# A four-stage kernel (recurrence, routed experts, attention, gated feed-forward): list padding split anew over three queues, context products one tile later, TensorE fillers moved

**Profile.** One profiled execution on the slowest core, in us unless ns is written; L12 is line 12 of the kernel. 1 busy time (PEld: TensorE's weight loads), 2 busy tenths in 40 slices (PEclk: granted clock), 3 DMA queues, 4 the chain that ended last, 5 costly groups with the idle time before them and its releaser, 6 DMA issues. The chain is left out here.

```text
span 444.1 us, 10389 instructions
## 1 busy us (share of the span) xinstructions
PE 397.6 (90%) x2765; PEld 323.8 (73%) x2765; DVE 334.0 (75%) x1334; ACT 245.1 (55%) x987; POOL 211.1 (48%) x239
## 2 busy tenths in 40 slices
PE   6799999999998786899999991698899999999985
PEld 2586677676764385899999991476778888887863
DVE  6657777777756483688777762589999999999973
ACT  2323333333331353555556662677798888877675
POOL 2012634444446542576555552123457677666530
PEclk9769998989999999999999996579999999999999
DMA  7799940001011432352222215100000000000000
GB/s 247 180 409 411 387 124 26 30 26 32 19 37 42 108 85 74 78 164 76 73 73 73 69 40 155 54 1 2 0 3 7 8 7 12 10 7 13 9 12 24
DMA packets 25714, 35.61 MB, mean 80 GB/s; under 512 B 4548, under 2 KB 18474, under 8 KB 25402
## 3 DMA queue, kind: packets, MB, share of 16 engines
q1 hardware_dynamic: 21242, 26.31, 18.4%
q0 software_dynamic: 3312, 7.21, 5.0%
q10 hardware_dynamic: 1104, 1.45, 1.0%
HBM read 25.53 MB, written 9.42 MB: 79 GB/s over the span
## 5 line engine op out<-in xcount | busy, mean ns | idle before, releaser
L826 PE MATMUL bank<-ident,wx 128*128 128x128 f32 x608 | 79.7, 279 | 17.2 <-ACT wx L631 12.3
L826 PEld LDWEIGHTS bank<-ident,wx 128*128 128x128 f32 x608 | 70.7, 144 | 30.0 <-issue 16.4
L539 ACT ACTIVATE rT<-bank,wbuf 128x128 f32<-128x128 f32 x220 | 62.9, 368 | 52.3 <-PE bank L691 52.3
L423 POOL DMA_INDIRECT said<-tiles_a,rows_y x55 | 59.0, 1072 | 53.2 <-DVE rows_y L1136 35.4
L691 PE MATMUL bank<-lower,onesb 128*128 128x512 bf16 x192 | 66.9, 406 | 2.9 <-POOL lower L376 2.1
L491 ACT ACTIVATE sT<-bank 128x16 f32<-128x16 f32 x128 | 23.6, 184 | 83.1 <-PE bank L691 83.1
L691 PE MATMUL bank<-wbuf,rT 128*128 128x128 f32 x440 | 58.3, 275 | 0.4 <-ACT rT L539 0.3
L691 PE MATMUL bank<-tiles_a,wbuf 128*128 128x128 f32 x440 | 58.4, 276 | 0.3 <-DVE tiles_a L1134 0.3
L691 PEld LDWEIGHTS bank<-gs,wpk 128*128 128x128 f32 x256 | 41.5, 203 | 21.2 <-DVE gs L1012 17.0
L691 PEld LDWEIGHTS bank<-wbuf,rT 128*128 128x128 f32 x440 | 53.5, 192 | 0.8 <-ACT rT L539 0.8
L691 PE MATMUL bank<-gs,wpk 128*128 128x16 f32 x256 | 49.3, 269 | 5.3 <-DVE gs L1012 4.0
(11 more groups left out here) (228 smaller groups left out, 833.8 us busy)
## 6 DMA issues: line engine op xcount, KB each, us to landing
wx<-in_wx SPq DMA_DIRECT2D x1, 12336.0 KB, 35.7
xin<-lists SPq DMA_DIRECT2D x55, 64.5 KB
wx<-in_b SPq DMA_DIRECT2D x1, 1536.0 KB, 40.4
lists<-dec SPq DMA_DIRECT2D x16, 64.5 KB, 1.7
ctxT<-in_ctxT SPq DMA_DIRECT2D x1, 1024.0 KB, 7.6
res_dram<-x SPq DMA_DIRECT2D x16, 64.0 KB
x<-res_dram POOLq DMA_DIRECT2D x1, 1024.0 KB, 5.7
out<-x SPq DMA_DIRECT2D x16, 64.0 KB, 1.5
```

What stands on the lines that cost most here:

```text
L423: pool.indirect_dma_start(said[:, :], bass.IndirectOffsetOnAxis(ap=rows_y[:, o % 8:o % 8 + 1], axis=0), yS[:, o % 4, :], None).then_inc(st ...
L539: ins = s.activation(hT[:, j % 2, tcol(c)], bank[2 + j % 2][:, tcol(c)], ACT.Gelu, bias=wbuf[:, j % 3, W_B1 + c:W_B1 + c + 1])
L826: return nc.tensor.matmul(o, i, ident[:], start=start, stop=True, is_transpose=True, skip_group_check=True)
```

**Old kernel.**

- time, median of 3: 447.55 us (445.26 to 447.93)
- profiled execution, its own time: 445.73 us
- its span: 444.1 us
- mean granted TensorE clock: 0.949
- TensorE matmul busy: 397.6 us (90%)
- VectorE busy: 334.0 us (75%)
- ScalarE busy: 245.1 us (55%)
- GpSimd busy: 211.1 us (48%)

**Reference program.**

```python
# 1. recurrence over 128 steps, batch 16
r = decay * r + kt * vt                      # k = v = ctx
inp = (qt * r) @ Wi.T + bi
gate = sigmoid(inp @ Wg.T + bg)
state = tanh((gate * state + (1 - gate) * inp) @ A.T + inp @ Bm.T)
x = x + state @ Wo.T + bo
# 2. 24 experts, top 2 of each token
scores = layernorm(x) @ gate_w + gate_b
x = x + layernorm(x) + sum_e combine_e * (gelu(layernorm(x) @ w1_e + b1_e) @ w2_e + b2_e)
# 3. attention of each sequence on ctx
score = (layernorm(x) @ W_in.T) @ ctx.T      # masked, softmax
x = x + tanh(concat(layernorm(x), p @ ctx) @ W_out.T + b_out)
# 4. per-token attention among 16 heads, then 8 experts weighed by a softmax
x = x + out @ Wo + bo
x = x + sum_e gate_e * (h2 @ We_e)
```

**Patch.**

- Zero fills of the 24 experts: before, SP 0 and 1, ScalarE's queue 2 and 3, GpSimd 4 to 9, SP 10 to 23 in pairs behind the loads of tiles 3 to 9. After, GpSimd does 4 to 13, and SP 14 to 23, one behind each load of tiles 3 to 12. GpSimd's load of `bqkv` still stands behind its fills.
- The bias rows' round trip through DRAM (`rows_dram`) goes from SP, where the large weight load `wx` stood behind it, to GpSimd's queue.
- The two context products of a tile and their evictions come one tile later.
- Each scatter waits for a `gs` product of the recurrence.
- The running total of the routing ranks is kept in `endrow`, with one VectorE operation less a tile and one less at the end.
- Fillers: 24 to 14 before the expert stage, 42 new ones before the last loop, one or two behind each of its matmul groups in its first five iterations, and two fewer in the drain of the recurrence.

```diff
--- before.py
+++ after.py
@@ -27,7 +27,7 @@
 EPS, RMS_EPS = 1e-5, 1e-6
 BLOCKS = ((0, 8), (8, 24), (32, 32), (64, 32), (96, 32))
 BIG = -1e30
-FILL_AT = (0, 2, 4, 10, NE)
+FILL_AT = (0, 2, 4, 8, 14, NE)
 Y_AT = (0, 2, 6, 11, 16)
 YG = [g for g in range(4) for _ in range(Y_AT[g], Y_AT[g + 1])]
 LW = D + 1
@@ -117,7 +117,6 @@
         ecap = sb("ecap", [P, NE])
         pick = [sb(f"pick{k}", [P, TILES, NE]) for k in range(2)]
         picks = sb("picks", [P, 2, NE], BF16)
-        total = sb("total", [P, NE])
         rank = sb("rank", [P, NE])
         junkr = sb("junkr", [P, 2, NE])
         slotf = sb("slotf", [P, 2, TILES])
@@ -276,11 +275,10 @@
         def g512(g):
             return slice(g * 512, (g + 1) * 512)
 
-        def zero_fill(eng, g, filled):
-
-            for e in range(FILL_AT[g], FILL_AT[g + 1]):
-                end = eng.value_load(endrow_i[0:1, e:e + 1], min_val=0, max_val=NE * CAP - P)
-                eng.dma_start(lists[bass.ds(end, P), :].rearrange("(p a) c -> p (a c)", a=ZW), zeros).then_inc(filled, 16)
+        def zero_fill(eng, e, filled):
+
+            end = eng.value_load(endrow_i[0:1, e:e + 1], min_val=0, max_val=NE * CAP - P)
+            eng.dma_start(lists[bass.ds(end, P), :].rearrange("(p a) c -> p (a c)", a=ZW), zeros).then_inc(filled, 16)
 
         def load_y(eng, k):
 
@@ -289,7 +287,7 @@
                 some = slice(Y_AT[g], Y_AT[g + 1])
                 eng.dma_start(yg[k][:, some, :], y[:, some, :]).then_inc(ld_y[g], 16)
 
-        DRAIN_FILL = {2: 7, 9: 1, 12: 6, 18: 4}
+        DRAIN_FILL = {2: 6, 12: 6, 18: 4}
         FIRST, STOP = -AHEAD * STEPS + 4, (TILES + BEHIND) * STEPS
 
 
@@ -312,10 +310,6 @@
             sp.dma_start(lens_i[:], a["lens"].to_broadcast([P, B])).then_inc(ld_moe, 16)
             sp.dma_start(bcb[:], a["bcb"].to_broadcast([P, D + NX])).then_inc(ld_moe, 16)
 
-            sp.wait_ge(rows3, 1)
-            sp.dma_start(rows_dram.rearrange("k (p c) -> p k c", p=RP), rowb).then_inc(st_rows, 16)
-            sp.wait_ge(st_rows, 16)
-            sp.dma_start(rows, rows_dram).then_inc(ld_rows, 16)
             sp.dma_start(wx[:, :, 0:W_B2], a["wx"]).then_inc(ld_moe, 16)
             sp.dma_start(wx[:, :, W_B2:WX], a["b2"].to_broadcast([P, NE, D])).then_inc(ld_moe, 16)
 
@@ -325,7 +319,8 @@
 
             sp.wait_ge(k_made, 6)
             sp.wait_ge(endrow_ok, 1)
-            zero_fill(sp, 0, st_zero[0])
+            for e in range(FILL_AT[0], FILL_AT[1]):
+                zero_fill(sp, e, st_zero[0])
 
             sp.wait_ge(tab_ok, 1)
             row = [sp.value_load(tab[1:2, j:j + 1], min_val=0, max_val=NE * CAP - P) for j in range(2)]
@@ -345,13 +340,12 @@
                 if j == FILL_AT[2]:
                     sp.wait_ge(st_zero[2], 16 * (FILL_AT[3] - FILL_AT[2]))
                 if j == FILL_AT[3]:
-                    sp.wait_ge(st_zero[0], 16 * (FILL_AT[1] + NE - FILL_AT[3]))
+                    sp.wait_ge(st_rows, 16 * (2 + FILL_AT[4] - FILL_AT[3]))
+                if j == FILL_AT[4]:
+                    sp.wait_ge(st_zero[0], 16 * (FILL_AT[1] + NE - FILL_AT[4]))
                 sp.dma_start(xin[:, u, :], lists[bass.ds(row_j, P), :]).then_inc(ld_in[u], 16)
-                if 3 <= j < 10:
-                    for e in range(FILL_AT[3] + 2 * (j - 3), FILL_AT[3] + 2 * (j - 2)):
-                        end = sp.value_load(endrow_i[0:1, e:e + 1], min_val=0, max_val=NE * CAP - P)
-                        sp.dma_start(lists[bass.ds(end, P), :].rearrange("(p a) c -> p (a c)", a=ZW),
-                                     zeros).then_inc(st_zero[0], 16)
+                if 3 <= j < 3 + NE - FILL_AT[4]:
+                    zero_fill(sp, FILL_AT[4] + j - 3, st_zero[0])
 
             for u in range(4):
                 sp.wait_ge(st_y[u], 16 * ((NT - u + 3) // 4))
@@ -391,6 +385,12 @@
                 if (m := tile(j + 2)) is not None:
                     pool.wait_ge(ln1_var, m + 1)
                     g.tensor_tensor(rs1[:, m:m + 1], ve1[:, m:m + 1], mhalf[:, 0:1], ALU.pow).then_inc(ln1_rstd, 1)
+                if j == -2:
+                    pool.wait_ge(rows3, 1)
+                    pool.dma_start(rows_dram.rearrange("k (p c) -> p k c", p=RP), rowb).then_inc(st_rows, 16)
+                if j == -1:
+                    pool.wait_ge(st_rows, 16)
+                    pool.dma_start(rows, rows_dram).then_inc(st_rows, 16)
                 if (i := tile(j - 1)) is not None:
 
                     pool.wait_ge(ln2_var, i + 1)
@@ -401,6 +401,8 @@
                     if i == 0:
                         pool.wait_ge(k_iota, 7)
                     for k, source in enumerate((xn_row, xn_row2)):
+                        if (n := (j + 1) * STEPS + 2 * k) <= T:
+                            pool.wait_ge(gs_ok, n)
                         if k == 1:
                             pool.wait_ge(row2_ok, i + 1)
                         pool.indirect_dma_start(lists[:, :], bass.IndirectOffsetOnAxis(ap=sloti[:, k, i:i + 1], axis=0),
@@ -411,7 +413,8 @@
                     g.tensor_tensor(x[:, i, :], x[:, i, :], xn[:, i, :], ALU.add).then_inc(res_ok, 1)
             pool.wait_ge(k_made, 6)
             pool.wait_ge(endrow_ok, 1)
-            zero_fill(pool, 2, st_zero[2])
+            for e in range(FILL_AT[2], FILL_AT[4]):
+                zero_fill(pool, e, st_zero[2] if e < FILL_AT[3] else st_rows)
             pool.wait_ge(p_o, TILES)
             pool.dma_start(bqkv[:, 0:3 * D], a["bqkv"]).then_inc(ld_bqf, 16)
 
@@ -509,16 +512,17 @@
                     act.wait_ge(p_xT, i + 1)
                     ge(act, p_sc, i - 1)
                     s.activation(xnT[:, i % 2, :], bank[5][:, 0:P], ACT.Copy).then_inc(s_xT, 1)
-                if k == 5 and (b := tile(j - 1)) is not None:
+                if k == 5 and (b := tile(j - 2)) is not None:
                     act.wait_ge(p_kw, b + 1)
                     s.activation(ctxT[:, tcol(b)], bank[4][:, P:2 * P], ACT.Copy, scale=-1.0).then_inc(s_kw, 1)
-                if k == 7 and (b := tile(j)) is not None:
+                if k == 7 and (b := tile(j - 1)) is not None:
                     act.wait_ge(p_v, b + 1)
                     s.activation(cw2[:, b, :], bank[3][:, 2 * P:3 * P], ACT.Copy).then_inc(s_v, 1)
 
             act.wait_ge(k_made, 6)
             act.wait_ge(endrow_ok, 1)
-            zero_fill(act, 1, st_zero[1])
+            for e in range(FILL_AT[1], FILL_AT[2]):
+                zero_fill(act, e, st_zero[1])
             act.wait_ge(ld_moe, 112)
             act.wait_ge(ld_w, 16)
             act.wait_ge(p_wkv, 2)
@@ -715,7 +719,7 @@
                 if k == 1 and (m := tile(j + 1)) is not None:
                     pe.wait_ge(retd, m + 1)
                     ge(pe, s_gate, m)
-                    ge(pe, s_v, m - 1)
+                    ge(pe, s_v, m - 2)
                     pe.wait_ge(ld_w, 16)
                     mm(bank[3][:, 0:P], W("WiT"), ret[:, m % 2, :]).then_inc(p_inp, 1)
                 if k == 1 and (i := tile(j - 2)) is not None:
@@ -725,15 +729,16 @@
                 if k == 3 and (m := tile(j + 1)) is not None:
                     pe.wait_ge(s_inp, m + 1)
                     mm(bank[3][:, P:2 * P], W("WgT"), inp[:, m % 2, :]).then_inc(p_gate, 1)
-                if k == 4 and (b := tile(j - 1)) is not None:
-                    pe.wait_ge(x1_ok, b + 1)
+                if k == 4 and (b := tile(j - 2)) is not None:
+                    pe.wait_ge(x1_ok, min(b + 2, TILES))
+                    pe.wait_ge(s_v, b + 1)
                     mm(bank[4][:, P:2 * P], W("Win"), ctxT[:, tcol(b)]).then_inc(p_kw, 1)
                 if k == 0 and (i := tile(j - 1)) is not None:
 
                     pe.wait_ge(state_ok, (i + 1) * STEPS)
-                    pe.wait_ge(ld_rows, 32)
+                    pe.wait_ge(st_rows, 32)
                     ge(pe, x1_ok, i)
-                    ge(pe, s_kw, i)
+                    ge(pe, s_kw, i - 1)
                     mm(bank[4][:, 0:P], ones3[:], rows[:, R_BO0:R_BO0 + D], stop=False)
                     mm(bank[4][:, 0:P], sT[:, tcol(i)], W("Wo0T"), start=False).then_inc(p_o, 1)
                 if k == 5 and (m := tile(j + 2)) is not None:
@@ -758,10 +763,10 @@
                 if k == 7 and (m := tile(j + 1)) is not None:
                     pe.wait_ge(s_ginp, m + 1)
                     mm(bank[m % 2][:, 0:P], W("AT"), ginp[:, m % 2, :], start=False, stop=False).then_inc(p_u, 1)
-                if k == 6 and (b := tile(j)) is not None:
+                if k == 6 and (b := tile(j - 1)) is not None:
                     ge(pe, s_v, b)
                     pe.wait_ge(ld_d, 48)
-                    ge(pe, s_gate, min(b + 2, TILES))
+                    ge(pe, s_gate, min(b + 3, TILES))
                     mm(bank[3][:, 2 * P:3 * P], ctxT[:, tcol(b)], W("Wo2T")).then_inc(p_v, 1)
 
             pe.wait_ge(s_v, TILES)
@@ -771,12 +776,12 @@
             mm(bank[6][0:1, 2 * D:4 * D], bd, wkv[:, D:3 * D]).then_inc(p_wkv, 1)
```

(28 more changed lines are left out.)

**After the run.** The kernel now needs 1.2% less time.

The changed kernel takes 441.65 us (median; 438.47 to 444.0) against 446.29 us of the kernel before, timed beside it (445.26 to 447.93): ratio 0.988, 95% interval 0.985 to 0.992. That is 4.6 us less. The profiled execution took 439.15 us, its span 437.4 us, its mean granted TensorE clock 0.969 (0.949 before). The profiled pair lies 6.6 us apart, 2 us more than the medians, so single stretches are compared here, and the sum is judged by the medians.

A forecast was written before the change was run, and what follows sets the result against it. The clearest loss was SP's paired fills pacing the expert stage's loads. From 447.55, expert stage -5.5, last loop -1.5, start -1.5 and recurrence moves -0.5 gave 438.5 us, range 432.5 to 444.5.

The forecast's parts named there:

- main cause: Start of the expert stage: SP's two fills behind each load hold five tiles back; one fill a load gains 7.5 us.
- the start and the recurrence: Kernel start and recurrence: 1.5 us gain, uncertain, at the start; 0.5 us at most from the recurrence's moves.
- The give-back by the load of `bqkv`: Third expert tile: the load lands near 160, VectorE waits; gives back the 2.2 us and some 2 us more.
- Ten fewer fillers ahead of the stage: Before the expert stage's first transpose: ten fewer of 24 fillers free up to 2.2 us.
- The last loop's fillers: Last loop: 42 fillers bring its ramp up at full clock; those between groups cost about 1 us; net -1.5 us.
- the earlier bias rows and weight load: Kernel start: bias rows land earlier and the large weight load moves up, -1.5 us, uncertain.
- the later context products, the scatters' waits and the shorter rank chain: Recurrence: these moves are worth -0.5 us at most; most of the recurrence stays as it is.

**Why the time came out at 441.65 us.**

The forecast was 438.5 us, with 432.5 to 444.5 as its range. It took 9.0 us off a time before of 447.55 us, the median of three runs; over eight runs the kernel before takes 446.29 us, so the change gained 4.6 us, 4.4 us less than forecast. The direction and the main cause were right. One step had the wrong sign: 2.0 us of gain were forecast for the start and the recurrence, and the moves there cost 2.5 us. That difference, 4.5 us, is about what is missing; the other steps were off by 1 us or less.

**Main cause: the expert stage's loads were paced by SP's zero fills, and the new split takes that away.** The forecast read 3.47 us a tile for tiles 5 to 10 against 1.96 us afterwards, and put 7.5 us on it. In the changed kernel these tiles take 10.2 us instead of 17.3, a gain of 7.2 us. The transposes of tiles 5 to 10 waited 0.2 to 1.7 us for their loads before, and no longer wait for them. The new split put alone into the kernel before brought it from 446.30 to 440.55 us (ratio 0.988, 0.984 to 0.991), as much as the whole change. With the pairs alone put back into the changed kernel it took 445.41 us, all but 0.9 us of the time of before; SP's loads stood 3.31 us apart again, and each of these transposes waited 1.1 to 1.6 us for its load. With one fill per load SP needs 2.24 us; the forecast had estimated 2.3.

**The give-back by the load of `bqkv` (a row of biases that VectorE adds up in the third tile): right.** The forecast said that GpSimd's load of bqkv goes to about 157.6 us and lands near 160, and that VectorE waits for it in the third tile. It was issued at 157.64 and VectorE waited 3.43 us, until 159.99. With that load put ahead of the fills the kernel took 439.54 us, 2.1 us less, and not the whole 3.4, since SP's 2.24 us per load are above the 1.9 us of a tile: four transposes then waited 0.2 to 0.5 us for their loads. The wait can cost more than its length. In two of the four profiled kernels in which this load stands behind ten fills and TensorE has 14 fillers, the clock was 0.50 for 3 to 7 us right behind it (VectorE had waited 3.7 and 4.35 us, TensorE 3.1 and 3.5 us), and in the other two it stayed at 1.00 (VectorE 3.4 and 4.2 us, TensorE 1.9 and 2.5 us). From the last tanh of the recurrence to the last tile the stage shrank by 5.0 us (126.5 to 121.5) in the profiled executions; the forecast had -5.5.

**Ten fewer fillers ahead of the stage: 2.2 us were freed at most, 0.8 us came.** The first load was not there (1.43 us of wait), and the gain ran into the wait for `bqkv`: with 24 fillers and the new fills VectorE waited 1.6 us for it, with 14 it waited 3.4. The forecast had given this gain back as well (2.2 us of the give-back), so its sum did not suffer.

**The last loop's fillers: the size about right, the mechanism only in part.** Net 1.5 us were forecast, from the 42 fillers that fill the idle wait ahead of the loop, less a cost of the ones between the matmul groups. From its first transpose to its last output product the loop took 164.4 us before and 162.3 after; without all these fillers the changed kernel took 443.88 us, 2.2 us more, of which its loop in the profiled execution, 163.1 us, shows 0.8. Before, TensorE was idle for 9.7 us, the granted clock was 0.50, that is 1.2 GHz, and the ramp ran at it until about 293 us. Filled, it stays at 1.00 (2.4 GHz). With the 42 alone, however, the clock began at 1.00, was 0.50 again from about 277 to 290 us, and the loop took 164.1 us, no less than without any. In the traces it is the fillers between the groups, which the forecast took for a cost, that keep the clock up: all four profiled kernels that have them ran the loop in 162.3 us, the four that lack them in 163.1 to 164.7. The time with the 42 alone, 441.8 us (ratio 0.987, 0.980 to 0.994), can't be told from that of the changed kernel, so the use of the fillers in between rests on the traces. The page "TensorE: Matmul & The Clock Gate" of the Trainium skill (Part 1, "Wait — 56ns, not 53.3ns?") puts back-to-back matmuls of 512 columns at 215.7 ns at the full clock; the trace agrees, the 42 fillers take 9.23 us with a last one of 0.38, which is 216 ns each.

**The failed step: the start and the recurrence.** The forecast gave 1.5 us of gain to the earlier bias rows and weight load, and up to 0.5 us to the later context products, the scatters' waits and the shorter rank chain. With the rows' round trip, the products and the waits put back together as they were, the kernel took 439.14 us (ratio to before 0.983, 0.979 to 0.987) against 441.65 (0.988, 0.985 to 0.992): they cost 2.5 us, where a gain was forecast. The kernel before, timed beside each of the two, took 446.30 and 446.29 us. The runs lay at 437.3 to 439.8 us and at 438.5 to 444.0 us, and the two intervals overlap by 0.002. So the times show that the moves cost something; in which way they cost it isn't shown. The traces point to two, of which neither is shown to be the cause:

- The clock in the recurrence. The last tanh came at 134.2 to 135.8 us (mean 135.2) in the three kernels without these moves, and at 135.4 to 138.4 (mean 136.9) in the five with them. The mean granted clock of the first 34 us was 0.80, 0.90 and 0.90 without, and 0.73 to 0.80 with. Over the next 100 us it was 0.97 in all three without, and 0.94 or 0.95 in the five with. The first low stretch is over by 31 us without the moves; in three of the five with them it lasted to 38 to 40 us. But these are single executions, and the spread among kernels with the same code of the recurrence is as wide: the last tanh differs by 3.0 us among the five, and TensorE spent 13 to 14 us at the lower clock near 17 to 31 us in one and 7 us in another of two kernels that lack the moves and have the same recurrence. The mean clock of whole executions, for which there are more runs, doesn't settle it either: it was 0.959 to 0.972 in the changed kernel and 0.961 to 0.973 with the moves put back, and at 0.961 to 0.965 the first took 440.3 to 443.1 us and the second 439.4 to 439.6. The windows of two kernels, first with the moves (the one that loads `bqkv` ahead of the fills), then with the moves put back as they were:

```profile
20.00:30.00 10.00, 8.95 (x38) 6.84 (x37) 6.10 (x27) 2.34 (x11) 1.11 (x3) 0.50 1.02 411
30.00:40.00 10.00, 9.94 (x45) 7.78 (x44) 4.66 (x29) 2.69 (x14) 1.53 (x3) 0.51 1.03 410
```

```profile
20.00:30.00 10.00, 7.68 (x35) 6.49 (x36) 5.38 (x25) 2.29 (x10) 1.24 (x3) 0.66 0.95 356
30.00:40.00 10.00, 9.66 (x65) 7.26 (x63) 6.61 (x41) 3.78 (x20) 1.82 (x4) 1.00 1.02 407
```

  In the second pair of lines TensorE does 65 matmuls in the ten microseconds in which the first does 45. The columns are the busy time of PE, PEld, DVE, ACT and POOL, the granted clock, DMA share and GB/s.
- The drain, that is, the tiles' work behind the last step. The counts of all experts were known 8.3 us after the last tanh in every kernel with the moves, and 7.2 us after it without (8.9 in the kernel before, which also has the longer rank chain). The scatters that wait for the last gate product keep GpSimd from the last tile's reciprocal root until 2.9 us after the last tanh, against 2.2 us; the two context products that now come after the recurrence are the likely rest, which is only argued. In the trace of the kernel with the moves put back this lead was gone by tile 5 (163.75 us against 163.63), behind its 4.35 us of wait for `bqkv` and a clock of 0.50.

The forecast gave most of its gain to the bias rows. TensorE's wait for them was indeed 0.8 to 2.3 us in the three kernels without the moves and at most 0.8 us in the five with them, but nothing of it is left in the time. The earlier store of the rows, moreover, was slow to land: issued by GpSimd at 7.05 us, it held back the load until 15.75 us while SP's loads ran (DMA share 1.09 in the mean from 7 to 16 us). The page "DMA: Bandwidth & Descriptors" of the Trainium skill ("Queues, rings and completion order") says that a transfer's semaphore increment lands only after every earlier write of that DMA engine, across its queues; the trace agrees with it, with these 8.7 us, but doesn't prove it.

By single parts taken out of the changed kernel: fills 3.8 us, last fillers 2.2, recurrence part -2.5, together 3.5 of the 4.6 us measured; each of these differences is uncertain by 1 to 2 us, as the intervals show. They need not add up: the new split of the fills gave 5.75 us in the kernel before and 3.8 in the changed one, where VectorE waits longer for `bqkv`. The fewer fillers and the shorter rank chain were not run alone. Which of the three moves in the recurrence costs the time, the rows' round trip with the earlier weight load, the later products or the scatters' waits, stays open.

**What to carry to other kernels.**

Where a queue issues both loads that an engine waits for and other transfers, divide the spacing of its loads by the tile time: 3.3 us against 1.9 was the main gain here, and one transfer fewer per load (2.24 us) took nearly all of it. When work is moved to another queue, list what stands behind it there: a small load cost 2.1 us by standing behind ten fills instead of ahead of them. Judge moves inside a long serial loop by timing the kernel without them, over several executions, and not by the waits that they remove: here the wait became shorter and the kernel slower.

**What the runs showed of the hardware.**

- How long TensorE stayed at the lower clock near 17 to 40 us of the span varied from execution to execution of the same code: in five kernels with identical code of the recurrence the stretch is 13 to 14 us long in two and 20 to 24 in three; with the context products and bias rows of the kernel before it is 13 to 14 us in that kernel and about 7 us in all in two others, one of them with an identical recurrence. A tile of eight steps took 10.1 us at 0.50 instead of 7.3.
- A stall in the expert stage was followed by the lower clock in some executions: TensorE waited 3.1 and 3.5 us in two kernels and then ran at 0.50 for 3 to 7 us; it waited 1.9 and 2.5 us in two others and stayed at 1.00.
- GpSimd issued a fill, with its address from a register, about each 1.15 us. SP was hardly faster: two fills and a load took 3.31 us, one fill and a load 2.24, so 1.07 us a fill.
- After 9 us of fillers at full clock, a ramp with TensorE busy 2.90 of 5 us was back at 0.50 within it, and more matmuls between the groups held it at 1.00 at no cost that the loop's length shows.
